# Column attention: score products half a head ahead, the rsqrt chain in pieces, evacuation in front of exponentials, a first tile of its own

**Profiler page.** One profiled execution on the slowest core, in us unless ns is written; L12 is line 12 of the kernel. 1 busy time (PEld: TensorE's weight loads), 2 busy tenths in 40 slices (PEclk: granted clock), 3 DMA queues, 4 the chain that ended last, 5 costly groups with the idle time before them and its releaser, 6 DMA issues. The chain is left out here.

```text
span 1997.1 us, 28864 instructions
## 1 busy us (share of the span) xinstructions
PE 1823.8 (91%) x10088; PEld 1355.7 (68%) x10088; DVE 1369.0 (69%) x2566; ACT 738.7 (37%) x1406; POOL 524.1 (26%) x351
## 2 busy tenths in 40 slices
PE   3999999999997899999999732999999999999996
PEld 1544544544544798898898732888888878888885
DVE  4788888878775688888888755666655545555553
ACT  2666666666654122222232200332333323232321
POOL 2122232322221000000000000325344444434342
PEclk9999999999998899999999955999999999999998
DMA  4444444534531011101101120324343333434232
GB/s 146 129 109 121 125 119 112 126 93 101 149 74 43 11 42 55 63 32 63 63 32 63 53 106 21 106 85 123 123 134 111 101 112 100 136 117 122 90 100 27
DMA packets 116858, 181.59 MB, mean 91 GB/s; under 512 B 31112, under 2 KB 31112, under 8 KB 116752
## 3 DMA queue, kind: packets, MB, share of 16 engines
q1 hardware_dynamic: 100880, 146.62, 25.1%
q0 software_dynamic: 7168, 16.78, 4.1%
q10 hardware_dynamic: 8704, 16.78, 2.2%
HBM read 104.36 MB, written 25.17 MB: 65 GB/s over the span
## 5 line engine op out<-in xcount | busy, mean ns | idle before, releaser
L446 DVE TENSOR_REDUCE maxima<-ps_s 128x1 fp32r<-128x512 f32 x512 | 320.2, 684 | 121.9 <-PE ps_s L501 121.8
L372 ACT ACTIVATE probs<-ps_st 128x512 f32<-128x512 f32 x512 | 274.8, 605 | 227.9 <-PE ps_st L509 227.8
L1424 POOL TENSOR_TENSOR w_lo<-w_raw,w_hi 128x512 fp32r<-128x512 f32 x128 | 223.4, 1745 | 426.5 <-ACT w_hi L1417 411.0
L501 PE MATMUL ps_s<-k_stack,q_stack 96*128 96x512 f32 x512 | 242.1, 480 | 33.1 <-DMA q_stack<-q_nat 24.2
L1632 DVE CAST hidden_hi<-hidden 128x512 fp32r<-128x512 f32 x128 | 56.9, 444 | 305.0 <-ACT hidden L1582 154.4
L501 PEld LDWEIGHTS ps_s<-k_stack,q_stack 96*128 96x128 f32 x512 | 158.5, 310 | 155.0 <-issue 52.8
L1582 ACT ACTIVATE hidden<-ps_h 128x512 f32<-128x512 f32 x128 | 76.6, 599 | 461.6 <-PE ps_h L1705 461.6
L1431 DVE TENSOR_TENSOR w_lo<-w_raw,w_hi 128x512 fp32r<-128x512 f32 x128 | 216.7, 1694 | 0.0
L1705 PE MATMUL ps_h<-rows_t_hi,w_hi 128*128 128x512 f32 x512 | 206.4, 403 | 1.7 <-DVE rows_t_lo L1610 1.4
L1705 PE MATMUL ps_h<-rows_t_lo,w_hi 128*128 128x512 f32 x512 | 203.8, 398 | 2.3 <-issue 2.3
L1705 PE MATMUL ps_h<-rows_t_hi,w_lo 128*128 128x512 f32 x512 | 203.5, 397 | 0.0
(11 more groups left out here) (233 smaller groups left out, 3436.3 us busy)
## 6 DMA issues: line engine op xcount, KB each, us to landing
w_raw<-in_L_ffn_W SPq DMA_DIRECT2D x64, 1024.0 KB, 7.5
k_stack<-k_nat SPq DMA_DIRECT2D x128, 128.0 KB, 2.5
q_stack<-q_nat SPq DMA_DIRECT2D x128, 128.0 KB, 2.5
x_res<-in_x SPq DMA_DIRECT2D x8, 1024.0 KB, 5.8
ctx_nat<-in_ctx SPq DMA_DIRECT2D x32, 256.0 KB, 3.0
k_stack<-k_nat SPq DMA_DIRECT2D x128, 64.0 KB, 2.1
q_stack<-q_nat SPq DMA_DIRECT2D x128, 64.0 KB, 2.1
mem_raw<-in_ctx SPq DMA_DIRECT2D x16, 512.0 KB, 3.7
```

Of the source, the lines that this page charges most:

```text
L372: nc.scalar.activation(probs[:, k % 2, h, :], ps_st[n % RING][:], ACT.Exp, scale=SCALE).then_inc(ring_read, 1)
L446: nc.vector.tensor_reduce(maxima[:, h, j:j + 1], ps_s[(NT * n + j) % RING][:], AX, ALU.max).then_inc(reduced, 1)
L501: nc.tensor.matmul(ps_s[n % RING][:], q[:, j, :], k_stack[0:STACK, t % 3, h, :], start=True, stop=True).then_inc(s_done, 1)
L1424: self.nc.gpsimd.tensor_tensor(self.w1[1][:, r], self.raw(t)[0], self.w1[0][:, r], ALU.subtract).then_inc(self.w1_lo_done, 1)
```

**Old kernel.**

- time, median of 3 (range): 1998.54 us (1996.58 to 1999.61)
- the profiled execution's own time: 1998.99 us
- its span: 1997.1 us
- TensorE, VectorE, ScalarE, GpSimd busy, whole span: 91%, 69%, 37%, 26%
- mean granted TensorE clock: 0.962 of full
- TensorE busy, 100 to 200 us; 300 to 400 us: 95.35 us; 96.02 us
- VectorE busy in the same stretches: 82.26 us; 82.41 us
- granted clock 540 to 557.6 us: 0.90
- TensorE busy, 15 to 30 us; 30 to 45 us: 3.88 us; 6.86 us
- median of q_stack<-maxima, issue to landing: 2.0 us
- one issue of GpSimd's indirect DMA (L1513), median: 971 ns

**Reference program.**

```python
def _L0_xattn_ref(q, k, v):          # q = layernorm(x), k = v = ctx; (16, 256, 512)
    h = 8                            # a head is 256 / 8 = 32 rows
    qh = q.reshape(b * h, d // h, m)
    kh = k.reshape(b * h, d // h, -1)
    vh = v.reshape(b * h, c // h, -1)
    qk = jnp.einsum('bdm,bdn->bmn', qh, kh) * scale      # 512 x 512 for each head
    sm = jax.nn.softmax(qk, axis=-1)
    ret = jnp.einsum('bmn,bcn->bcm', sm, vh)
    return ret.reshape(b, c, m)
...
x = x + jnp.tanh(g_xattn[0]) * _L0_xattn_ref(_layernorm(x, axis=-1), ctx_2048, ctx_2048)
x = x + jnp.tanh(g_ffn[0]) * _L0_ffn_ref(...)
...
```

**Patch.**

- `scores` runs AHEAD = 2 products beyond one tile instead of four (a head), and strictly alternates with `scores_t`; the value transpose comes after `values`.
- ScalarE evacuates the sums of the tile before in front of the first exponential of round 1, not behind it.
- The rsqrt chain of VectorE is split into `guess`, three `newton` steps and `negated_mean`, put at different places of the tile; reciprocals follow rounds 1 and 2.
- Tile 0 of x is loaded, normalized and stacked with semaphores of its own. The query stacks of tiles 0 and 1 are issued by GpSimd, and TensorE waits for each head of tile 0 by itself.
- The order of SyncE's transfers and of GpSimd's residual changes.

```diff
+    AHEAD = 2
...
-            def stack_q(t, heads):
-                if t >= TILES:
-                    return
-                sp.wait_ge(q_lo_ready, t + 1)
...
+        def stack_q(eng, t):
+            if t >= TILES:
+                return
+            eng.wait_ge(q_lo_ready, t + 1)
+            for h in every:
+                eng.dma_start(q_stack[0:2 * ROWS, t % 3, h, :].bitcast(F32),
+                              q_nat[rows_of(h), t % 2, :, :].bitcast(F32)).then_inc(q_landed(t, h), 16)
+                eng.dma_start(q_stack[2 * ROWS:STACK, t % 3, h, :].bitcast(F32),
+                              q_nat[rows_of(h), t % 2, 1, :].bitcast(F32)).then_inc(q_landed(t, h), 16)
...
-            load_x(0)
-            for t in range(3):
-                load_ctx(t)
-            load_x(1)
-            load_x(2)
-            every = range(HEADS)
-            stack_k(0, every)
-            stack_q(0, every)
-            stack_k(1, every)
+            load_ctx(0)
+            load_x(0, 0, 1, first_x)
+            load_ctx(1)
+            load_x(0, 1, QUAD, x_loaded[0])
+            load_ctx(2)
+            stack_k(0)
+            stack_k(1)
+            load_x(1, 0, QUAD, x_loaded[1])
             for h in every:
                 move_max(0, h)
-            stack_q(1, every)
-            move_max(1, 0)
+            load_x(2, 0, QUAD, x_loaded[2])
             for t in range(TILES):
                 load_ctx(t + 3)
-                stack_k(t + 2, every)
+                stack_k(t + 2)
+                move_max(t + 1, 0)
+                stack_q(sp, t + 2)
                 move_max(t + 1, 1)
-                stack_q(t + 2, every)
                 move_max(t + 1, 2)
...
                 move_max(t + 1, 3)
-                move_max(t + 2, 0)
...
         @block.gpsimd
...
             k_lo(0)
             q_lo(0)
+            stack_q(nc.gpsimd, 0)
             k_lo(1)
             q_lo(1)
+            stack_q(nc.gpsimd, 1)
             k_lo(2)
             q_lo(2)
             for t in range(TILES):
-                residual(t - 2)
                 k_lo(t + 3)
+                residual(t - 1)
                 q_lo(t + 3)
...
         @block.scalar
...
             for t in range(TILES):
                 for k in range(NT):
-                    exps(t, k, 0)
                     if k == 1:
                         evacuate(t - 1, even, 0)
                         evacuate(t - 1, denominators, 1)
+                    exps(t, k, 0)
                     exps(t, k, 1)
...
         @block.vector
...
-            for t in range(QUAD):
-                statistics(t)
-            rstd_chain(0)
+            for part in range(2):
+                for t in range(0 if part == 0 else 1, 1 if part == 0 else QUAD):
+                    statistics(t)
+                guess(part)
+                for n in range(3):
+                    newton(part, n)
+                negated_mean(part)
+            for n in range(HEADS * NT + AHEAD):
+                maximum(n)
             for t in range(QUAD, 2 * QUAD - 1):
                 statistics(t)
-            for h in range(HEADS):
-                maxes(0, h)
-            maxes(1, 0)
             for t in range(TILES):
-                maxes(t + 1, 1)
-                reciprocals(t - 2, 1)
-                maxes(t + 1, 2)
-                statistics(t + 2 * QUAD - 1)
-                if t % QUAD == 0:
-                    rstd_chain(t // QUAD + 1)
-                maxes(t + 1, 3)
-                maxes(t + 2, 0)
-                reciprocals(t - 1, 0)
-            reciprocals(TILES - 2, 1)
+                part = t // QUAD + 2
+                for k in range(NT):
+                    for n in range(NT):
+                        maximum(NT * (HEADS * (t + 1) + k) + AHEAD + n)
+                    if k == 0:
+                        statistics(t + 2 * QUAD - 1)
+                        if t % QUAD == 0:
+                            guess(part)
+                        if t % QUAD == 1:
+                            newton(part, 2)
+                            negated_mean(part)
+                    if k == 1:
+                        reciprocals(t - 1, 0)
+                    if k == 2:
+                        reciprocals(t - 1, 1)
+                    if k == 3 and t % QUAD == 0:
+                        newton(part, 0)
+                        newton(part, 1)
...
         @block.tensor
...
             for t in range(TILES):
                 for k in range(NT):
-                    ahead = (t + 1, k + 1) if k + 1 < HEADS else (t + 2, 0)
-                    scores(*ahead, 0)
-                    scores_t(t, k, 0)
-                    scores(*ahead, 1)
-                    scores_t(t, k, 1)
-                    scores(*ahead, 2)
-                    scores_t(t, k, 2)
-                    scores_t(t, k, 3)
-                    if k == 2:
-                        v_transpose(t + 1)
-                    scores(*ahead, 3)
+                    for h in range(HEADS):
+                        scores(NT * (HEADS * (t + 1) + k) + AHEAD + h)
+                        scores_t(t, k, h)
                     if k == 0:
                         values(t - 1, NT - 1)
                     else:
                         values(t, k - 1)
+                    if k == 2:
+                        v_transpose(t + 1)
```

More of the change, by code:

```diff
@@ L144, in column_attention @@
     HEADS = 4
+    every = range(HEADS)
     ROWS = P // HEADS
@@ L187, in column_attention @@
         ctx_loaded = [sem(f"ctx_loaded{n}") for n in range(3)]
+        first_x = sem("first_x")
+        first_k = [sem(f"first_k{h}") for h in range(HEADS)]
+        first_q = [sem(f"first_q{h}") for h in range(HEADS)]
+        second_q = sem("second_q")
         stacked = [sem(f"stacked{n}") for n in range(3)]
@@ L207, in item, with wait_stacked, k_landed, q_landed @@
             return 1 + PER_TILE * t + HEADS * k + h + (1 if k == 3 and t + 1 < TILES else 0)
-        def stack_full(t):
-            return 256 * (t // 3 + 1)
+        def wait_stacked(eng, t, heads):
+            if t == 0:
+                for h in heads:
+                    eng.wait_ge(first_k[h], 32)
+                    eng.wait_ge(first_q[h], 32)
+            elif t == 1:
+                eng.wait_ge(stacked[1], 128)
+                eng.wait_ge(second_q, 128)
+            else:
+                eng.wait_ge(stacked[t % 3], 256 * (t // 3 + 1) - (256, 128, 0)[t % 3])
+        def k_landed(t, h):
+            return first_k[h] if t == 0 else stacked[t % 3]
+        def q_landed(t, h):
+            return first_q[h] if t == 0 else second_q if t == 1 else stacked[t % 3]
+        def stack_q(eng, t):
[7 more added lines that the diff above has]
+                              q_nat[rows_of(h), t % 2, 1, :].bitcast(F32)).then_inc(q_landed(t, h), 16)
+        def part_of(t):
+            return 0 if t == 0 else t // QUAD + 1
         def max_rows(t):
@@ L219, in _, with load_x @@
         def _(sp):
-            def load_x(q):
+            def load_x(q, n, m, landed):
                 if q < QUADS:
-                    sp.dma_start(x_res[:, QUAD * q:QUAD * q + QUAD, :],
-                                 x_t[:, QUAD * q:QUAD * q + QUAD, :]).then_inc(x_loaded[q], 16)
+                    sp.dma_start(x_res[:, QUAD * q + n:QUAD * q + m, :],
+                                 x_t[:, QUAD * q + n:QUAD * q + m, :]).then_inc(landed, 16)
             def load_ctx(t):
@@ L231, in load_ctx, with stack_k @@
                 sp.dma_start(ctx_nat[:, t % 3, :], ctx_t[t]).then_inc(ctx_loaded[t % 3], 16)
-            def stack_k(t, heads):
+            def stack_k(t):
                 if t >= TILES:
@@ L238, in stack_k @@
                     sp.wait_ge(ring_filled, item(t - 3, NT - 1, HEADS - 1) + 1)
-                for h in heads:
+                for h in every:
                     hi, lo = (k_nat[rows_of(h), t % 2, n, :].bitcast(F32) for n in range(2))
                     sp.dma_start(k_stack[0:2 * ROWS, t % 3, h, :].bitcast(F32),
-                                 hi.unsqueeze(1).broadcast_to([ROWS, 2, D])).then_inc(stacked[t % 3], 16)
-                    sp.dma_start(k_stack[2 * ROWS:STACK, t % 3, h, :].bitcast(F32), lo).then_inc(stacked[t % 3], 16)
-            def stack_q(t, heads):
-                if t >= TILES:
-                    return
-                sp.wait_ge(q_lo_ready, t + 1)
[L249 to L253, removed]
+                                 hi.unsqueeze(1).broadcast_to([ROWS, 2, D])).then_inc(k_landed(t, h), 16)
+                    sp.dma_start(k_stack[2 * ROWS:STACK, t % 3, h, :].bitcast(F32), lo
+                                 ).then_inc(k_landed(t, h), 16)
             def move_max(t, h):
@@ L260, in move_max @@
                              maxima[:, h, :].bitcast(F32)).then_inc(max_row[t % 2][h], 16)
-            load_x(0)
-            for t in range(3):
-                load_ctx(t)
-            load_x(1)
-            load_x(2)
-            every = range(HEADS)
-            stack_k(0, every)
```

(97 more changed lines are left out.)

**After the run.** The kernel now needs 2.4% less time.

| | before | after |
|---|---|---|
| time, median of 4 (range) | 1999.07 us (1996.58 to 2001.94) | 1951.16 us (1950.66 to 1952.29) |
| ratio after to before, 95% interval | | 0.9761 (0.9744 to 0.9778) |
| span of the profiled execution | 1997.1 us | 1948.4 us |
| first score product; last start of `values` | 26.12 us; 621.87 us | 19.93 us; 573.98 us |

What follows compares the result with a forecast made beforehand. Column attention was taken as bound by TensorE, 95 to 96% busy; start minus 9, maxima minus 7, evacuation minus 6 and product order minus 3 summed to minus 25, less 1 for the clock: 1974 us, 8 in 10 between 1963 and 1987.

Steps and rivals of the forecast that it cites:

- Single instead of paired transposed scores, and the transpose behind the values: TensorE's steady product order in column attention: predicted to save another 0.1 us a tile, minus 3 us.
- Evacuating first: Steady part: removes TensorE's 0.34 us wait every tile, but the fourth transposed score needs the delayed first exponential; minus 6 us.
- The maxima's waits: Steady part: TensorE's 7.8 us of waits for maxima, caused by VectorE's rsqrt chain; splitting it gives minus 7 us.
- Start: Start of attention: tile 0 normalized alone, query stacks from GpSimd, steady pattern some 9 us earlier; minus 9 us.
- Less 1 for a clock that dips a little more: Granted clock, 0.90 near 540 us before: predicted to dip a little more, taking 1 us off the gain.
- The way to the other side: SyncE's queue delays a head's last maximum 1.5 us in each of 32 tiles: 48 us lost, 2022 us; slower 0.07.

**Why the prediction was wrong: the products' order was worth five times the term.**

The direction was right (forecast 1974 us, 25 us faster; measured 1951.16 us, 47.9 us faster), the size was half. The main cause of the measured outcome is that TensorE, which bounds the attention, needs 16.60 us for a tile instead of 17.55: 0.95 us in each of some 31 tiles. Of these, 0.42 are the evacuation's wait in front of the values (ScalarE copies the sums out late), 0.44 the place of the value transpose and 0.08 the round in which single transposed scores replace a pair. Putting the transpose back between the score products cost 15.7 us, putting the evacuation back behind the first exponential 13.2 us.

- **"Single instead of paired transposed scores, and the transpose behind the values, save another 0.1 us a tile: minus 3."** This is the term that failed most: about 0.52 us a tile, 16 us. I took the spacing of the transposes for their own length and read TensorE's list of waits, where they do not stand. The list names only longer gaps between products; here most of the time was in a gap of the weight loader that the profile puts to "issue", and in a product that ran 0.60 us instead of 0.40 with nothing idle around it. With the transposes between score products, they wait about 0.25 us for the second exponential to free a bank, and the score behind them costs about 0.12 us more, as its weights load with the last short transpose and have 0.03 us of lead instead of 0.23. With the transposes directly in front of the values both are gone, and the kernel took 1955.43 us, 4.3 more than changed; what those 4.3 us are is open. The sizes of the two parts are read from the traces and were not measured one by one.
- **"Evacuating first removes the 0.34 us wait of every tile, but the fourth transposed score then needs the delayed first exponential; I count minus 6."** It brought 12.5 us. The objection holds for the order of products before: with the evacuation alone moved in the kernel before, the round of the evacuation fell by only 0.18 us, as the second of two adjacent transposed scores waited (0.86 us for the pair instead of 0.65). I judged a part of the change by the order that another part of it replaces. With alternating scores the fourth transposed score starts 1.87 us into the round, when the first exponential is just over, and nothing is given back.
- **The maxima's waits "are few and long, as the rsqrt chain of VectorE causes them; in pieces it fits VectorE's gaps: minus 7."** Right by the traces: 7.4 us from the long rounds. It does not fit entirely; 0.54 us are left in each of six rounds. No run took this part alone.
- **Start, "some 9 us earlier", "nothing behind it absorbs this: minus 9".** 5.7 us. Tile 0's normalization ended 4.4 us earlier, within the 4 to 5 estimated, and GpSimd issued the query stacks faster than the 1 us each I took from its indirect DMAs: the last of tile 1 was issued at 26.25 us. What I left out stood behind those transfers. GpSimd's issues hold up its own subtraction for tile 1's keys until 19.73 us, SyncE waits for it, and the key stacks land at 31.7 us, no earlier than before (31.2 us): TensorE waits 2.3 us for them. Then it waits 4.4 us for the first moved maximum, behind the megabyte of x put in front of it in SyncE's queue, and 1.8 us for a maximum that VectorE takes only behind the statistics of that load. With that load issued later the kernel took 1951.24 us, the same: the wait moved to VectorE, whose statistics wanted that very load.
- **"Less 1 for a clock that dips a little more".** The sign was wrong. From 60 to 560 us the changed kernel has a granted clock of 1.00 in every stretch read, while before it fell to 0.83 at 420 to 430 us and 0.91 at 540 to 560 us. Both dips came right behind a wait of TensorE (1.48 and 0.97 us), and the longest wait between 60 and 560 us is now 0.5 us, so fewer waits may be why they are gone; that was not tested, and five waits of 1.25 us before had no dip behind them. With the late query stacks these are the irregular rounds, 6.2 us that my sum did not have.
- **The way to the other side, maxima that come too late for the fourth transposed score, 2022 us.** The interval was estimated as 5.2 us and is 5.23 us; no wait for a moved maximum appears after 40 us.
- **Not in the forecast at all:** a gain from being half a head ahead. I took it for a loss of slack. With a whole head restored the kernel took 1958.35 us, 7.2 more, as each round ran 0.06 us longer. The fourth score of a round needs the bank that the round's first maximum frees, and half a head ahead that maximum comes 0.04 to 0.06 us sooner; why it does is argued, not shown.

**What to carry to other kernels.**

When an engine is 95% busy, do not price an order of its instructions by the list of waits; measure start to start over one period of the loop in the trace and compare it with the same products elsewhere in the loop, as a product that runs longer than its twin (0.60 against 0.40 us) hides a wait that the list of waits does not show. Judge each part of a change in the order that the whole change sets up: the evacuation's move was worth 0.18 us a tile alone and 0.42 with alternating products. Where DMA issues are given to another engine, ask what that engine then does later: here eight issues on GpSimd held up the subtraction that the next tile's key stacks need. And where a wait at the start is a transfer in an in-order queue, look for who needs the transfer that stands in front before moving it: here 4.4 us were moved to another engine and won nothing.

**What the runs showed of the hardware.**

- A score product whose weights are loaded ahead takes 0.40 us and lets the next start after 0.235 us; its weights (0.31 us) start with the product before it. Behind the transposes, which start 0.11 us apart, the load also starts with the last of them, and the score takes 0.60 us (weights at 293.13 us, score at 293.16, with the transposes put back between the scores). Behind the values, weights and score start together (312.24 us in the changed kernel) and the score takes 0.62 us. The transposes themselves load 0.03 us ahead behind a transposed score (287.58 for 287.61 us, with the transposes in front of the values).
- At the start the products run at half pace: scores and transposed scores start 0.43 us apart in the changed kernel until about 46 us and 0.235 us apart from 49 us on, as at the lower and the upper of TensorE's two levels (1.2 and 2.4 GHz). The trace's first record of the granted clock, 1.00, stands at 46.2 us in the changed kernel, 49.7 us with the quad loaded later and 52.1 us in the kernel before, where the pace rises; a view of an earlier stretch prints 1.00 although no record covers it. Before the rise TensorE of the changed kernel had worked only in pieces, with waits of 2.3, 4.4 and 1.8 us. In three variants whose program is the same up to there (the transposes between the scores, the transposes in front of the values, the evacuation put back), the first record stands at 50.2 to 50.5 us, and the first `values`, from 46.5 to 47.3 us on, ran 1.93 to 1.94 us: the moment of the rise differs by 4 us between executions of the same start. The Trainium skill's page "TensorE: Matmul & The Clock Gate", section "What's actually happening", gives these two levels and lets the recent activity of TensorE choose; the products' pace agrees with the two levels, and the first record with the pace.
- A plain DMA issued by GpSimd took 0.5 to 0.8 us (eight of them from 15.42 to 19.9 us). SyncE's stack issues took 0.59 to 0.69 us as a rule, and up to 1.3 us while GpSimd issued too (24.78 us).
- A 2 KB move of maxima lands in 2.0 us as a rule; issued at 29.44 us behind 1 MB of x, issued from 27.53 us on, the first let TensorE go at 37.89 us. The Trainium skill's page "DMA: Bandwidth & Descriptors", section "Queues, rings and completion order", says that each DMA engine consumes the descriptors of one issuer's ring in order; the trace agrees, as the megabyte landed at 37.66 us and the move behind it at 37.85 us.
